# Cross-attention and a quantised feed-forward: host-laid keys, values and weights, queries spread by on-chip transfers

### What is the reference?

```python
def attn(memory, query, b, seq_len):          # memory: 32 x 128 x 256, keys then values
    logits = einsum('bhqd,bhkd->bhqk', Q * 8 ** -0.5, Kh) + b
    logits = logits + -1e12 * (1 - valid)[:, None, None, :]
    return einsum('bhqk,bhkd->bhqd', softmax(logits), Vh)

def ffn(x):                                   # bitlinear rounds x to +-127 and w to -1, 0, 1
    return bitlinear(silu(bitlinear(x, w_gate)) * bitlinear(x, w_up), w_down)

x = x + attn(ctx_2048, layernorm(x), b, seq_len)
x = x + ffn(layernorm(x))                     # inner width 512
```

### What does the change do?

The host now passes keys already transposed (`keys`), values already beside their columns of ones and padded with zeros (`values`, 216 columns per batch where there were 128), weights already transposed, and x with tokens outermost. The chip drops the transposes and copies of keys, values and weights. Queries are transposed once, into a third of the `turned` bank; the other part of that bank takes the transposed hidden activations, and one ScalarE copy (`turned_copy`) of 128x384 empties both into `outT`. Four transfers per batch on the SyncE queue (`q_spread`) then write the query rows into a zeroed tile `q_wide`. The subtraction of the mean for the second normalisation (`xc_of`) goes from GpSimd to ScalarE, the residual sum (`x1_of`) from VectorE to GpSimd, a variance sum from GpSimd to VectorE, the quantiser's factors are computed in another form, and the transpose of the rounded x is in float16. All orders of stages are new; a batch's scores and its last stage lie 7 steps apart where they lay 12.

```diff
+STATS1 = 5
+Q_TURN = 2
+SCORE = 0
+SUM = -1
+MIX = -2
+NORM = -3
+FEED = -4
+HQ_TURN = -5
+DOWN_AT = -6
+FINISH = -7
...
         def _(sp):
-            for i in range(len(FIRST) - 1):
-                a, b = FIRST[i], FIRST[i + 1]
-                sp.dma_start(x_all[:, a:b, :], x[a:b].rearrange("b s d -> s b d")).then_inc(x_in[i], 16)
-                sp.dma_start(ctx_all[:, a:b, :], ctx[a:b].rearrange("b s d -> s b d")).then_inc(ctx_in[i], 16)
+            load_x(0)
+            load_k(0)
+            load_x(1)
+            load_v(0)
...
+            load_x(4)
+            load_k(4)
+            load_v(4)
...
+            def q_spread(t, k):
+                p = t.side(k)
+                if not t.has(k - 1):
+                    sp.wait_ge(wide_zeroed, 1)
+                sp.wait_ge(turned_out, t.value(k) + OUT_OF_Q)
+                if t.has(k - 2):
+                    sp.wait_ge(scored, t.count(k - 2))
+                for j in range(PLACES):
+                    sp.dma_start(q_wide[j:128:PLACES, p, j, :], outT[j:128:PLACES, p, 0:128]).then_inc(spread[p], 16)
             def step(t):
-                t.run(store, 0)
+                t.run(store, FINISH)
+                t.run(q_spread, Q_TURN)
...
         def _(act):
+            def turned_copy(t, k):
+                p = t.side(k)
+                first = 0 if t.has(k + Q_TURN) else 128
+                last = 128 + NC * 64 if t.has(k + HQ_TURN) else 128
...
+                act.activation(outT[:, p, first:last], turned[:, first:last], ACT.Copy).then_inc(turned_out, 1)
...
+            def xc_of(t, k):
...
+                act.activation(xc[:, p, :], row(x_all, t, k), ACT.Identity, bias=mean2[:, p, 0:1], scale=-1.0).then_inc(xc_done, 1)
...
             def step(t):
-                t.run(k_out, -1)
-                t.run(hqT_out, -9)
-                t.run(xqT_out, -6)
-                t.run(weigh, -2)
-                t.run(tanh_of, -6)
-                t.run(q_out, 0)
-                t.run(sums_of, -3)
+                t.run(tanh_of, FEED)
+                t.run(weigh, SCORE)
+                t.run(xqT_out, NORM)
+                t.run(sums_of, SUM)
+                t.run(xc_of, MIX)
+                any_turned(t, 0)
...
         def _(pe):
             def score(t, k):
                 p = t.side(k)
-                pe.wait_ge(kT_done, t.count(k))
-                pe.wait_ge(qT_done, t.count(k))
+                arrived(pe, k_in, t, k)
+                pe.wait_ge(spread[p], 64 * (t.value(k) // 2 + 1))
...
             def step(t):
-                t.run(score, -2)
-                t.run(hq_turn, -9)
-                t.run(k_turn, -1)
-                t.run(sums_turn, -4)
-                t.run(project_up, -7)
-                t.run(xq_turn, -6)
-                t.run(project_gate, -6)
-                t.run(q_turn, 0)
-                t.run(down, -9)
-                t.run(sum_keys, -3)
+                t.run(score, SCORE)
+                t.run(project_up, FEED)
+                t.run(sum_keys, SUM)
+                t.run(xq_turn, NORM)
+                t.run(hq_turn, HQ_TURN)
+                t.run(q_turn, Q_TURN)
+                t.run(down, DOWN_AT)
+                t.run(project_gate, NORM)
+                t.run(sums_turn, SUM)
```

More of the change, by code:

```diff
@@ L119, in side, with attention_feed_forward @@
         return (self.step + k) % sides
-def attention_feed_forward(nc, x, ctx, seq_len, key_bias, w_gate, w_up, w_down, out):
-    B, S, D = x.shape
-    INNER = w_gate.shape[0]
+def attention_feed_forward(nc, x, keys, values, seq_len, key_bias, w_gate, w_up, w_down, out):
+    S, B, D = x.shape
+    INNER = w_gate.shape[1]
     NC = INNER // S
@@ L129, in attention_feed_forward @@
     VW = HD + 1
-    APART = D + HD
+    PAIR = 3 * VW
+    VALUES = HEADS // 2 * PAIR
+    TAIL = 32 - PAIR + VW
     assert S == D == 128 and NC == 4 and ROWS == 32
@@ L294, in arrived, with run @@
                 eng.wait_ge(sems[-1], 16)
-        def run(step, last):
-            for s in range(B + last):
+        def run(step):
+            for s in range(-STATS1, B - FINISH):
                 step(Turn(s, B))
@@ L324, in heads_of, with also_decided, value_columns, load_x @@
                 head(slot, n)
+        def also_decided(eng, t):
+            if t.shift:
+                eng.wait_ge(verdict, 1)
         def row(tile, t, k):
             return tile[:, t.at(k), :].rearrange("p b d -> p (b d)")
+        def value_columns(t, k, head, wide):
+            a, i = divmod(head, 2)
+            if t.shift:
+                first = a * PAIR + i * VW
+                return v_now[:, first:first + wide]
+            first = t.value(k) * VALUES + a * PAIR + i * VW
+            return v_all[:, first:first + wide]
         @block.sync
         def _(sp):
-            for i in range(len(FIRST) - 1):
+            def load_x(i):
                 a, b = FIRST[i], FIRST[i + 1]
-                sp.dma_start(x_all[:, a:b, :], x[a:b].rearrange("b s d -> s b d")).then_inc(x_in[i], 16)
-                sp.dma_start(ctx_all[:, a:b, :], ctx[a:b].rearrange("b s d -> s b d")).then_inc(ctx_in[i], 16)
+                sp.dma_start(x_all[:, a:b, :], x[:, a:b, :]).then_inc(x_in[i], 16)
+            def load_k(i):
+                a, b = FIRST[i], FIRST[i + 1]
+                sp.dma_start(k_all[:, a:b, :], keys[:, a:b, :]).then_inc(k_in[i], 16)
+            def load_v(i):
+                a, b = FIRST[i] * VALUES, FIRST[i + 1] * VALUES
+                sp.dma_start(v_all[:, a:b], values[:, a:b]).then_inc(v_in[i], 16)
+            load_x(0)
+            load_k(0)
+            load_x(1)
+            load_v(0)
+            load_k(1)
+            load_x(2)
+            load_v(1)
+            load_k(2)
+            load_x(3)
+            load_v(2)
+            load_k(3)
+            load_v(3)
+            load_x(4)
+            load_k(4)
+            load_v(4)
             def store(t, k):
@@ L594, in step @@
[L594 to L614 removed]
+            w_sum_of(GATE)
@@ new lines, in _, with any_turned @@
+            w_sum_of(UP)
+            w_sum_of(DOWN)
+            def any_turned(t, k):
+                if t.has(k + Q_TURN) or t.has(k + HQ_TURN):
+                    turned_copy(t, k)
+            def step(t):
+                t.run(tanh_of, FEED)
[4 more added lines that the diff above has]
+                any_turned(t, 0)
+                t.once(w_out_gate, 1)
+                t.once(w_out_up, 2)
+                t.once(w_out_down, 2)
+                t.once(w_columns_out, 3)
@@ L632, in batch @@
                 heads_of(act, b, head)
-                for stage in (sums_of, xqT_out, tanh_of, hqT_out):
+                for stage in (sums_of, xc_of, xqT_out, tanh_of, hqT_again):
                     t.run(stage, 0)
@@ L710, in score @@
                     rows = slice(ROWS * g, ROWS * (g + 1))
-                    last = pe.matmul(scores[:, 512 * g:512 * (g + 1)], kT[rows, p, :], qT[rows, p, :], start=True, stop=True)
+                    last = pe.matmul(scores[:, 512 * g:512 * (g + 1)], k_all[rows, t.value(k), :],
+                                     q_wide[rows, p, :, :].rearrange("p j q -> p (j q)"), start=True, stop=True)
                 last.then_inc(scored, 1)
@@ L748, in xq_turn @@
                 p = t.side(k)
+                if t.has(k - 1):
+                    pe.wait_ge(silu_done, t.count(k - 1))
+                else:
+                    pe.wait_ge(halves_made, 4)
                 pe.wait_ge(xr_done, t.count(k))
-                if t.has(k + XQ_AFTER_GATE):
-                    pe.wait_ge(silu_done, t.count(k + XQ_AFTER_GATE))
-                if t.has(k + XQ_AFTER_K_TURN):
-                    pe.wait_ge(kT_done, t.count(k + XQ_AFTER_K_TURN))
-                pe.transpose(xq_ps, xr[:, p, :], ident_f[:, :]).then_inc(xq_turned, 1)
+                low = xr[:, p, :].bitcast(F16).rearrange("p (n two) -> p n two", two=2)[:, :, 0]
+                pe.transpose(xq_ps, low, ident_h[:, :]).then_inc(xq_turned, 1)
             def project_gate(t, k):
@@ L779, in hq_turn @@
                 p = t.side(k)
+                if not t.shift:
+                    pe.wait_ge(turned_out, t.value(k) + OUT_OF_HQ - 1)
                 pe.wait_ge(hr_done, t.count(k))
-                if t.has(k - 1):
-                    pe.wait_ge(hqT_done, t.count(k - 1))
-                if t.has(k + HQ_AFTER_Q_TURN):
-                    pe.wait_ge(qT_done, t.count(k + HQ_AFTER_Q_TURN))
                 low = hr[:, p, :].bitcast(F16).rearrange("p (n two) -> p n two", two=2)[:, :, 0]
                 for c in range(NC):
-                    last = pe.transpose(turned_h[:, c * 128:(c + 1) * 128], low[:, c * 128:(c + 1) * 128], ident_h[:, :])
+                    last = pe.transpose(turned_h[:, 256 + c * 128:256 + (c + 1) * 128], low[:, c * 128:(c + 1) * 128], ident_h[:, :])
@@ L788, in hq_turn @@
                 last.then_inc(hq_turned, 1)
             def down(t, k):
-                p = t.side(k)
+                if t.shift:
```

(84 more changed lines are left out.)

425 lines of the change are left out of this document (169 added, 256 removed).

### What does the profiler show before the change?

One profiled execution on the slowest core, in us unless ns is written; L12 is line 12 of the kernel. 1 busy time (PEld: TensorE's weight loads), 2 busy tenths in 40 slices (PEclk: granted clock), 3 DMA queues, 4 the chain that ended last, 5 costly groups with the idle time before them and its releaser, 6 DMA issues.

```text
span 189.2 us, 6135 instructions
## 1 busy us (share of the span) xinstructions
PE 145.8 (77%) x1878; PEld 92.6 (49%) x1907; DVE 145.7 (77%) x709; ACT 135.5 (72%) x235; POOL 108.2 (57%) x273
## 2 busy tenths in 40 slices
PE   0077987888888888888888888888888888674541
PEld 0043564445555555555555555555555554442231
DVE  2534056588898989899989898988888888999861
ACT  2255778888888888888888888888888887743210
POOL 5255336557676757676767676767675455555120
PEclk9999999999999999999999999999999999999555
DMA  1999950000000000000000000000000000000100
GB/s 40 300 321 325 326 192 2 5 0 3 16 17 14 17 16 17 16 19 16 14 17 14 19 14 17 16 21 14 17 14 17 16 17 17 14 16 17 31 14 28
DMA packets 12944, 9.59 MB, mean 51 GB/s; under 512 B 1008, under 2 KB 12272, under 8 KB 12912
## 3 DMA queue, kind: packets, MB, share of 16 engines
q1 hardware_dynamic: 11424, 8.39, 15.0%
q10 hardware_dynamic: 1488, 0.80, 1.5%
HBM read 7.09 MB, written 2.10 MB: 49 GB/s over the span
## 4 chain that ended last, share of the span: by engine, by line
PE 69%; ACT 10%; issue 7%; DVE 6%; DMA 4%; ACTq 1%; POOL 0%; DVEq 0%; POOLq 0%
PE scores L711 19%; PE outs L728 16%; PE turned L688 8%; PE gates L762 6%; PE turned L787 5%; PE gates L754 5%; ACT xqT L572 4%; DMA w_raw<-in_w_up 4%; PE ups L799 4%; ACT kT L538 4%; PE gates L700 3%; DVE silu_g L973 1%; ACT probs L555 1%; PE ups L800 1%; PE ups L651 1%
## 5 line engine op out<-in xcount | busy, mean ns | idle before, releaser
L555 ACT ACTIVATE probs<-scores,bias_all 128x2048 f32<-128x2048 f32 x32 | 62.8, 1963 | 0.0
L711 PE MATMUL scores<-qT,kT 32*128 32x512 f32 x256 | 38.4, 670 | 1.4 <-ACT probs L555 1.1
L728 PE MATMUL outs<-probs,v_ones 128*32 128x128 f32 x1024 | 34.6, 276 | 0.8 <-issue 0.8
L688 PE MATMUL turned<-ident_f,q_apart 128*128 128x128 f32 x128 | 21.2, 292 | 11.1 <-POOL q_apart L412 9.9
L456 POOL TENSOR_SCALAR hr<-h,h_fac 128x512 f32<-128x512 f32 x32 | 22.2, 692 | 11.5 <-issue 6.5
L438 POOL TENSOR_SCALAR xc<-x_all,neg 128x128 f32<-128x128 f32 x32 | 12.0, 376 | 29.1 <-DVE x_fac L966 27.9
L728 PEld LDWEIGHTS outs<-probs,v_ones 128*32 128x32 f32 x1024 | 26.1, 109 | 4.7 <-issue 2.0
L412 POOL TENSOR_SCALAR q_apart<-x_all,neg,rstd 128x128 f32<-128x128 f32 x32 | 14.3, 447 | 20.5 <-PE turned L688 19.8
L973 DVE SCALAR_TENSOR_TENSOR silu_g<-tanh_g,gates 128x512 f32<-128x512 f32 x32 | 21.9, 686 | 3.7 <-ACT tanh_g L581 1.9
L983 DVE SCALAR_TENSOR_TENSOR h<-ups,prod_s,silu_g 128x512 f32<-128x512 f32 x32 | 23.7, 741 | 0.0
L581 ACT ACTIVATE tanh_g<-gates,gate_s 128x512 f32<-128x512 f32 x32 | 22.1, 689 | 2.1 <-PE gates L762 2.1
(11 more groups left out here) (89 smaller groups left out, 293.1 us busy)
## 6 DMA issues: line engine op xcount, KB each, us to landing
ctx_all<-in_ctx SPq DMA_DIRECT2D x1, 2048.0 KB, 15.2
result<-x_all SPq DMA_DIRECT2D x32, 64.0 KB, 1.5
ctx_all<-in_ctx SPq DMA_DIRECT2D x1, 1024.0 KB, 11.7
ctx_all<-in_ctx SPq DMA_DIRECT2D x2, 256.0 KB, 7.0
ctx_all<-in_ctx SPq DMA_DIRECT2D x1, 512.0 KB, 9.5
x_all<-in_x SPq DMA_DIRECT2D x1, 512.0 KB, 9.2
x_all<-in_x SPq DMA_DIRECT2D x2, 128.0 KB, 5.8
w_raw<-in_w_gate ACTq DMA_DIRECT2D x1, 256.0 KB, 6.8
```

Source lines behind the costliest of these rows:

```text
L555: act.activation(probs[:, p, :, :].rearrange("p h q -> p (h q)"), scores[:, :], ACT.Exp, bias=bias_all[:, t.at(k)], scale=SCALE).then_inc( ...
L688: last = pe.transpose(turned[:, 128 * j:128 * (j + 1)], q_apart[:, p, 128 * j:128 * (j + 1)], ident_f[:, :])
L711: last = pe.matmul(scores[:, 512 * g:512 * (g + 1)], kT[rows, p, :], qT[rows, p, :], start=True, stop=True)
L728: last = pe.matmul(sums_ps[32 * c:32 * (c + 1), 128 * r:128 * (r + 1)], pair[:, 32 * i:32 * (i + 1)], probs[:, p, 2 * (4 * r + c) + i, :], ...
```

### How long did it take before?

| | |
|---|---|
| time, median of 3 runs | 189.76 us (189.6 to 189.91) |
| span of the profiled execution (its own time beside this is not given) | 189.2 us |
| TensorE (PE) busy | 145.8 us, 77% |
| VectorE (DVE) busy | 145.7 us, 77% |
| ScalarE (ACT) busy | 135.5 us, 72% |
| GpSimd (POOL) busy | 108.2 us, 57% |
| granted TensorE clock | 0.9 or more of full speed up to the last three of 40 slices, 0.5 in those |
| on the chain that ended last | PE 69%, ACT 10%, issue 7%, DVE 6%, DMA 4% |

### What did the forecast say?

The prediction took a late first query, then the loop through the single scores bank, to bound the kernel: start 28 + 31 intervals 133 + drain 21.5, about 182.5 us, between 171 and 192, with 0.73 for faster.

### Faster or slower?

New time over old: 1.0122, so slower.

The change made the kernel slower by 1.2%: 192.09 us (median of four runs, 190.59 to 193.5) against 189.68 us, ratio 1.0122 with a 95% interval of 1.0064 to 1.0179. The forecast was 182.5 us, faster. The kernel before, timed again beside the later runs, had medians of 190.27, 191.19 and 190.87 us, so the loss may be as small as 0.5%.

The account below looks back on a forecast made before the run.

Parts of the forecast that it names:

- the drain: After the last exponential starts: seven steps for twelve, one batch's chain through feed-forward and store, 21.5 us, 6.7 less.
- the interval: Between successive exponentials: closed by the single scores bank, VectorE keeping nearly all its work; 4.3 us, 31 making 133 us.
- The start: Up to the first exponential: first query spread at about 26 us, behind the loads; exponential near 28, 12 us later.
- the loop through the single scores bank: Within each interval: exponential, two copies, transpose of the sums and next scores, about 4.1 us with overlaps and handovers.
- the forecast's own rival: In each interval: late query transfers hold scores to 4.6 us; with the late start about 193 us; slower given 0.24.
- The sum: Over the whole span: start 28, intervals 133 and drain 21.5 added to about 182.5 us, predicted as the result.

### Why was the prediction wrong?

The measured outcome, 192.09 us against 189.68, has one main cause: **the query transfers come behind all the input loads, on the same queue**. The last of the first query's four transfers was issued at 11.25 us and landed 14.8 us later, at 26.06, beside the last load of that queue (25.35), so the first exponential started at 28.4 us in place of 15.5. With the same bytes issued in pieces, most of them behind later query transfers, it started at 16.2 us. These 12.9 us outweigh all that the change gained: 9.8 us over the 31 intervals between exponentials and 2.1 us in the drain. The Trainium skill's page "DMA: Bandwidth & Descriptors", in "Queues, rings and completion order", says that each transfer engine consumes a queue's descriptors in the order of its ring; the landings at 25.35 and 26.06 us agree. How much of the 12.9 us is this order, and how much that loads and queries share the same transfer engines, is not separated: with the late loads on another queue the start was 21.9 us, but the queries still stood behind 1.5 MB of loads on theirs.

The forecast had this late start in it. The steps of it that failed are the drain, put 4.6 us too short, the interval, whose sum left out two limits, and a span that was called a time. Point by point:

- **The start: right.** The forecast said that the first query could not be spread until the loads were through, at about 26 us, with the first exponential near 28. The transfers landed at 26.06 us, the exponential started at 28.4.
- **The interval: mechanism incomplete, size off by 0.08.** It was put at 4.3 us, from the loop through the single scores bank (4.1) and VectorE, which "keeps nearly all its work". It measured 4.38, which is 2.7 us over 31 steps. The loop does close in 4.04: 12 of the 31 intervals show it, and 27 with both limits below removed. What held it back were two limits that the sum left out.
  - One is near the forecast's own rival, held to be less likely: the four transfers of a query holding the scores back, to 4.6 us in every interval. They did so in 12 of the 31 intervals, which average 4.79 us; the other 19 average 4.12. A query's transfers normally land 3.5 us after the first issue, in time; in the 12 it took 4.1 to 5.1 us, each time beside a 16 KB transfer of program code. That the code makes them late is not shown, since no run varied it.
  - The other was VectorE, whose busy time rose from 145.7 to 148.5 us in all. Moving the residual sum to GpSimd freed it of 0.28 us per batch, and two instructions on 128x1 that read two tensors now ran beside GpSimd: one took 385 ns, the other 303 where it took 142 before. Written with a scalar operand they took 204 and 197. The Trainium skill's "SBUF — State Buffer", in "SBUF: two separate sides", says that VectorE and GpSimd share a port pair that one instruction holds to its end, and counts VectorE instructions with two inputs in on-chip memory among those that need it. The trace agrees: 29 of the 32 instructions of the first kind ended 2 to 5 ns after GpSimd's instruction, and the two with nothing beside them took 149 and 150 ns.
  - Turning the queries a step earlier gave an interval of 4.27 us, the scalar operands 4.32, both 4.08. A cut of 0.27 us in VectorE's work alone, the peak over half the columns, gave no gain in time (192.92 us) and 0.08 us in the later intervals, because late transfers still held the scores.
- **The drain: wrong, by 4.6 us, the largest error.** It was put at 21.5 us, as one batch's chain through the feed-forward and the store, without a working; it measured 26.1. After the last exponential, steps go on at nearly full length (the peak of the hidden row starts at 165.95, 169.99, 173.99, 177.56 and 181.36 us), since batches in later stages still pass through the same fixed orders. The busy time of the kernel after in four stretches of the drain (PE, PEld, DVE, ACT, POOL, clock, DMA share, GB/s):

```profile
164.00:168.00 4.00, 2.98 (x54) 1.96 (x55) 3.95 (x19) 3.55 (x6) 1.99 (x5) 1.00 0.07 20
168.00:172.00 4.00, 2.62 (x46) 1.70 (x46) 3.96 (x20) 1.69 (x5) 2.03 (x6) 1.00 0.06 18
172.00:176.00 4.00, 1.54 (x12) 0.79 (x12) 3.96 (x19) 1.48 (x4) 2.02 (x5) 0.86 0.06 18
176.00:180.00 4.00, 2.62 (x17) 1.54 (x16) 3.47 (x13) 1.35 (x3) 1.08 (x3) 0.50 0.07 20
```

  VectorE is as full as in the middle up to 176 us, 12 us after the last exponential began, though ScalarE is busy less than half of the time by then. How much of a step is VectorE's own work stays open: with 0.27 us less of it per batch the drain fell only from 25.0 to 24.5 us, while the two scalar operands, 0.29 us less, took it from 26.1 to 25.0. From 176 us on, the granted TensorE clock was 0.50, the lower of its two levels; what this cost is not shown. The kernel before ends at that level too.
- **The sum: spans were added and the result was called a time.** Time is 1.75 us longer than the span in the kernel before (190.05 and 188.3) and 1.8 in the kernel after, so 182.5 as a span would have been 184.3 as a time. That is in both kernels and no part of the slowdown.
- **The rival's 193 us was near by luck.** Its own terms, 28 + 31 x 4.6 + 21.5, add up to 192.1, and the measured 192.09 came from other ones: a shorter interval, a longer drain and the time outside the span.

The errors of the forecast's own sum all point one way: 0.4 in the start, 2.7 in the middle, 4.6 in the drain and 1.8 outside the span are 9.5 of the 9.6 us missed. The idea of the change was sound, and its cost lay in where things stood: with the loads in pieces, the queries one step earlier and two operands rewritten, the kernel takes 168.89 us, 0.883 of the kernel before.

### What carries over to other kernels?

Before a dependency is put on a queue, look at what that queue already holds: a transfer of 1.8 us took 14.8 behind the loads. Issuing the loads in pieces between such transfers took this away; a piece after every second batch lengthened no step, while with a piece after every batch early steps took up to 7.4 us. When an engine is 99% busy and a cut in its work brings little, look for a second limit of the same height and remove both together (0.06 and 0.11 us alone, 0.30 together). A transfer that is in time in the median can still be late in 12 of 30 batches: compare its last landing with the start of its reader, batch by batch. A drain is priced by the steps that the pipeline still has to make, and not by one item's latency.

### What was not expected of the hardware?

Two VectorE instructions on 128x1 that read two tensors took up to 0.42 us in the middle, and ended with the GpSimd instruction beside them; with a scalar operand in place of the second tensor they took 0.20 us beside the same work. Alone, the form with two tensors took 0.15 us. Issuing a transfer of 16 KB within the chip took 0.594 us in the median, 2.38 for the four of one query when nothing delayed them, and its landing 1.8; beside a 16 KB transfer of program code one issue took up to 1.77 us. The loads, which the host now lays out in longer pieces per partition, ran at up to 436 GB/s where they had run at up to 326.
